# Graph layer on one core: the node products interleaved with the counts of round 0, the bias as one matmul

**Trace summary.** How to read it: one execution, slowest core, us unless ns; L and a number is a source line. 1 busy time by engine, 2 the same in 40 slices (tenths; PEclk the granted TensorE clock), 3 DMA queues, 4 the chain that set the end, 5 groups by cost and what they waited for, 6 DMA issues and landing times.

```text
span 764.8 us, 22839 instructions
## 1 busy us (share of the span) xinstructions
PE 674.9 (88%) x9327; PEld 601.6 (79%) x9327; DVE 609.7 (80%) x1156; ACT 459.3 (60%) x952; POOL 267.2 (35%) x196
## 2 busy tenths in 40 slices
PE   3699757797988888999999998998999999998995
PEld 3466656687887877898899897797898898898895
DVE  7732849686999967888898897887998998998982
ACT  3044539774756555576666665565666667666772
POOL 2210400020143374653762745655455365200000
PEclk9999889898999999999999999999999999999998
DMA  6813391553447556477568258466566658545400
GB/s 188 272 60 117 77 232 36 152 179 131 143 136 255 170 172 202 146 252 216 178 201 268 78 169 283 128 218 194 194 206 219 190 187 261 189 165 195 139 15 18
DMA packets 81511, 130.58 MB, mean 171 GB/s; under 512 B 12100, under 2 KB 25126, under 8 KB 81303
## 3 DMA queue, kind: packets, MB, share of 16 engines
q1 hardware_dynamic: 73230, 115.79, 47.0%
q0 software_dynamic: 7200, 12.39, 6.0%
q10 hardware_dynamic: 974, 0.90, 0.5%
HBM read 125.80 MB, written 3.23 MB: 169 GB/s over the span
## 4 chain that ended last, share of the span: by engine, by line
PE 52%; DVE 8%; issue 4%; ACT 2%; DMA 1%; DVEq 0%; POOL 0%; POOLq 0%
PE x_ps L777 27%; PE count_ps L764 11%; PE win_ps L659 10%; DVE key_hot L919 2%; PE win_ps L666 2%; DVE row_hot L919 2%; PE misc_ps L789 1%; DMA x_gathered<-in_x_dram,x_index 1%; DVE onehot L885 1%; ACT counts L1491 1%; ACT counts L1496 0%; DVE y L970 0%; DVE sums_e L909 0%; DVEq L896 0%; DVE stats L991 0%
## 5 line engine op out<-in xcount | busy, mean ns | idle before, releaser
L777 PE MATMUL x_ps<-x_parts,counts 128*125 128x256 f32 x2254 | 393.4, 302 | 10.0 <-ACT counts L1496 7.8
L1499 ACT CAST counts<-count_ps 128x490 fp32r<-128x490 f32 x552 | 320.7, 604 | 123.0 <-PE count_ps L764 115.9
L777 PEld LDWEIGHTS x_ps<-x_parts,counts 128*125 128x125 f32 x2254 | 301.4, 190 | 13.6 <-ACT counts L1496 11.1
L600 POOL DMA_INDIRECT x_gathered<-in_x_dram,x_index x144 | 211.7, 1470 | 237.5 <-PE count_ps L764 223.4
L764 PE MATMUL count_ps<-key_hot,row_hot 125*128 125x98 bf16 x2875 | 217.7, 210 | 22.2 <-ACT counts L1499 12.7
L919 DVE TENSOR_TENSOR row_hot<-iota_bf,row 125x3200 bf16<-125x3200 bf16 x115 | 209.2, 1819 | 23.8 <-PE count_ps L764 15.6
L764 PEld LDWEIGHTS count_ps<-key_hot,row_hot 125*128 125x128 bf16 x2875 | 150.6, 99 | 53.2 <-ACT counts L1499 14.4
L919 DVE TENSOR_TENSOR key_hot<-iota_bf,key 125x2500 bf16<-125x2500 bf16 x115 | 167.2, 1454 | 0.0
L659 PE MATMUL win_ps<-edges,onehot 128*32 128x128 f32 x3232 | 117.8, 285 | 17.2 <-DMA edges<-in_edge_attr_dram 7.8
L659 PEld LDWEIGHTS win_ps<-edges,onehot 128*32 128x32 f32 x3232 | 92.9, 114 | 35.3 <-issue 28.3
L909 DVE TENSOR_TENSOR sums_e<-sums_e,win_ps 128x128 f32 x110 | 31.7, 288 | 98.6 <-PE win_ps L666 66.3
(11 more groups left out here) (204 smaller groups left out, 435.7 us busy)
## 6 DMA issues: line engine op xcount, KB each, us to landing
edges<-in_edge_attr_dram SPq DMA_DIRECT2D x101, 1024.0 KB
resid<-in_x_dram SPq DMA_DIRECT2D x25, 125.0 KB
out_dram<-y SPq DMA_DIRECT2D x25, 125.0 KB
x_gathered<-in_x_dram,x_index POOLq DMA_INDIRECT x144
region<-in_dst_dram ACTq DMA_DIRECT2D x1, 768.0 KB
win_src<-in_src_dram,clipped_int POOLq DMA_INDIRECT x23
x_index<-in_src_dram SPq DMA_DIRECT2D x9, 8.0 KB, 6.1
region<-in_L_gnn_W_node_dram SPq DMA_DIRECT2D x1, 64.0 KB
```

Source lines behind the costliest of these rows:

```text
L600: pool.indirect_dma_start(out=x_gathered[:, i, :], out_offset=None, in_=x[:, :], in_offset=bass.IndirectOffsetOnAxis(ap=x_index[:, k, i:i ...
L777: mm = pe.matmul(x_ps[m % 2][0:PB, h * 2 * D:(h + 1) * 2 * D], counts[h][:, b, :], x_parts[:, b, :, :].rearrange("p k d -> p (k d)"), star ...
L1499: ins = act.copy(counts[h][:, :, at - h * PB:at - h * PB + FILL * 2], nodes)
```

**Old kernel.**

| what | value |
|---|---|
| time, median | 766.24 us |
| profiled execution, its own time | 766.58 us |
| its span in the trace | 764.8 us |
| PE busy | 674.9 us (88%) |
| DVE busy | 609.7 us (80%) |
| ACT busy | 459.3 us (60%) |

**Computes.**

```python
# x (6250,128), edge_attr (206250,128); src, dst (206250,), dst ascending
h = x @ W_node.T + b_node
e = edge_attr @ W_edge.T + b_edge
msg = (h[src] + e) @ W_msg.T + b_msg
s = segment_sum(msg, dst)                     # one sum per node
deg = segment_sum(ones, dst)
out = layernorm(x + s / maximum(deg, 1)[:, None])
```

**Patch.** The keys of round 0 are turned ahead of the weight products, and its first hots are made right after the weights are copied. The 15 chunk steps, all in the lead slots before, are laid out anew: steps 0 to 4 in the lead, steps 5 to 14 one behind each of the first ten fills of round 0. The chunks then have two banks of their own in turn (`x_ps[0]` and the third count bank), and the first 14 fills use the other two count banks. The bias of a chunk, a float32 matmul with a row of ones, becomes one fp32r matmul with 33 rows, of which row 0 is the high part of the bias, row 32 the rest, and the others zero. The counts that start the two large searches of dst go to another bank, and some VectorE and GpSimd work of the lead changes order.

```diff
-    X_STEPS = [range(0, 4), range(4, 8), range(8, 11), range(11, 13), range(13, XCHUNKS + 2)]
+    X_LEAD = [range(0), range(0, 2), range(2, 3), range(3, 4), range(4, 5)]
+    X_LATE = 5
+    EARLY_FILLS = XCHUNKS + 2 - X_LATE + 4
         def chunk_bank(c):
-            return count_ps[(c + 2) % COUNT_BANKS]
+            return (x_ps[0], count_ps[COUNT_BANKS - 1])[c % 2]
+
+        def fill_bank(fill):
+            return count_ps[fill % 2 if fill < EARLY_FILLS else fill % COUNT_BANKS]
...
 # TensorE, make_x(c)
-                if c >= COUNT_BANKS:
-                    pe.wait_ge(x_lo_ready, c - COUNT_BANKS + 1)
+                if c == 0:
+                    pe.wait_ge(count_taken, NEAR)
+                    pe.wait_ge(bias_split, 1)
+                if c >= 2:
+                    pe.wait_ge(x_lo_ready, c - 1)
-                pe.matmul(bank[:, 0:n * D].rearrange("p (b d) -> p b d", d=D), ones[0:1, :],
-                          bias_row[0:1, :].rearrange("p (b d) -> p b d", b=1).to_broadcast([1, n, D]), start=True, stop=False)
+                pe.matmul(bank[:, 0:n * D].rearrange("p (b d) -> p b d", d=D), two_rows[0:33, :],
+                          bias_parts[0:33, :].rearrange("p (b d) -> p b d", b=1).to_broadcast([33, n, D]), start=True, stop=False)
...
 # TensorE, count_fill(g, f)
-                if fill >= COUNT_BANKS:
+                if fill < EARLY_FILLS:
+                    if fill >= 2:
+                        pe.wait_ge(bank_moved, fill - 1)
+                elif fill == EARLY_FILLS:
+                    pe.wait_ge(x_lo_ready, XCHUNKS)
+                else:
                     pe.wait_ge(bank_moved, fill - COUNT_BANKS + 1)
-                else:
-                    pe.wait_ge(x_lo_ready, XCHUNKS - COUNT_BANKS + 1 + fill)
...
 # TensorE, the slots
+                    for i in X_LEAD[t]:
+                        x_step(i)
                     place_windows(u)
                     if t == 0:
                         pe.wait_ge(count_taken, 2)
                         count_blocks(2)
                         turn_weights()
+                        turn_keys(0)
                         make_weights()
-                    if t == 1:
-                        turn_keys(0)
-                    for i in X_STEPS[t]:
-                        x_step(i)
...
                     count_fill(g, f)
                     at = s * FILLS + f
+                    if X_LATE + g * FILLS + f < XCHUNKS + 2:
+                        x_step(X_LATE + g * FILLS + f)
...
 # VectorE, the slots
                 if t == 1:
+                    copy_weights()
                     begin_near(2)
-                    copy_weights()
+                    split_bias()
+                    make_hots(0)
+                    find_near(1)
                     block_counts(3)
-                    check_sorted()
-                    make_keys(0)
...
                 if u == 0:
+                    make_keys(0)
                     dve.wait_ge(wm_turned, 1)
...
-                if u == 1:
-                    find_near(1)
-                    make_hots(0)
+                if u == 2:
+                    check_sorted()
...
 # ScalarE, the slots
                 if u < LEAD:
                     t = blocks_at[u][0]
+                    if t == 0:
+                        spread_keys(0)
                     if t == 1:
-                        spread_keys(0)
-                    for i in X_STEPS[t]:
+                        take_bias()
+                    for i in X_LEAD[t]:
                         x_step(i)
...
                     move_bank(g * FILLS + f)
+                    if X_LATE + g * FILLS + f < XCHUNKS + 2:
+                        x_step(X_LATE + g * FILLS + f)
```

More of the change, by code:

```diff
@@ L155, in gnn_layer @@
     pool_loads = sorted([(ROUND_FILLS * (m - 3) + 10, 0, m) for m in range(NEAR, ROUNDS)] + [(x_fill[k][i], 1, k * TILES + i) for k in range(XBLOCKS) for i in range(TILES)])
-    X_STEPS = [range(0, 4), range(4, 8), range(8, 11), range(11, 13), range(13, XCHUNKS + 2)]
+    X_LEAD = [range(0), range(0, 2), range(2, 3), range(3, 4), range(4, 5)]
+    X_LATE = 5
+    EARLY_FILLS = XCHUNKS + 2 - X_LATE + 4
+    assert EARLY_FILLS == SPLIT + 2 and EARLY_FILLS % 2 == 0 and EARLY_FILLS % COUNT_BANKS == COUNT_BANKS - 1
     with ExitStack() as ctx:
@@ L212, in gnn_layer @@
         key_hot = sb("key_hot", [P, 2, BATCH, KPAD], BF16)
+        two_rows = sb("two_rows", [64, P], F32R)
+        bias_parts = sb("bias_parts", [64, D], F32R)
         row4 = sb("row4", [P, 2, PB, 4], BF16)
@@ L364, in gnn_layer @@
         weights_ready = sem("weights_ready")
+        bias_high = sem("bias_high")
+        bias_split = sem("bias_split")
         early_done = sem("early_done")
@@ L444, in chunk_bank, with count_col @@
         def chunk_bank(c):
-            return count_ps[(c + 2) % COUNT_BANKS]
+            return (x_ps[0], count_ps[COUNT_BANKS - 1])[c % 2]
+        def fill_bank(fill):
+            return count_ps[fill % 2 if fill < EARLY_FILLS else fill % COUNT_BANKS]
         def window(k, i):
             return max(0, LOWEST[k][0] * i + LOWEST[k][1]), HIGHEST[k][0] * i + HIGHEST[k][1]
+        def count_col(k):
+            return x_ps[0][0:PB, k:k + 1] if k < NEAR else misc_ps[0:PB, FIN - JOBS + k - NEAR:FIN - JOBS + k - NEAR + 1]
         block = ctx.enter_context(nc.Block())
@@ L585, in _ @@
             load_near(1)
+            load_near(2)
             load_window(1)
-            load_near(2)
             load_job(0)
@@ L623, in count_blocks @@
                 pe.wait_ge(before_ready, k + 1)
+                if k >= NEAR:
+                    free_misc()
+                    misc_counts[0] = k + 1
                 for j in range(TILES):
-                    mm = pe.matmul(x_ps[0][0:PB, k:k + 1], before_hot[k][0:NS, j, :], ones_bf[0:NS, 0:1], start=(j == 0), stop=(j == TILES - 1))
+                    mm = pe.matmul(count_col(k), before_hot[k][0:NS, j, :], ones_bf[0:NS, 0:1], start=(j == 0), stop=(j == TILES - 1))
                 mm.then_inc(counted, 1)
+            misc_slots, misc_degrees, misc_counts = [0], [0], [0]
+            turns, ends = [0], [0]
             count_blocks(0)
@@ L743, in free_misc @@
                     pe.wait_ge(deg_copied, 1)
-            misc_slots, misc_degrees = [0], [0]
-            turns, ends = [0], [0]
+                if misc_counts[0] > 0:
+                    pe.wait_ge(count_taken, misc_counts[0])
             def turn_keys(m):
@@ L758, in count_fill @@
                 fill = g * FILLS + f
-                if fill >= COUNT_BANKS:
+                if fill < EARLY_FILLS:
[4 more added lines that the diff above has]
+                else:
                     pe.wait_ge(bank_moved, fill - COUNT_BANKS + 1)
-                else:
-                    pe.wait_ge(x_lo_ready, XCHUNKS - COUNT_BANKS + 1 + fill)
                 for k in range(FILL):
-                    mm = pe.matmul(count_ps[fill % COUNT_BANKS][:, k * KEYS:(k + 1) * KEYS], row_hot[0:WE, g % 2, f * FILL + k, :],
+                    mm = pe.matmul(fill_bank(fill)[:, k * KEYS:(k + 1) * KEYS], row_hot[0:WE, g % 2, f * FILL + k, :],
                                    key_hot[0:WE, g % 2, f * FILL + k, 0:KEYS], start=True, stop=True)
@@ L772, in apply_counts @@
                         pe.wait_ge(x_lo_ready, XCHUNKS)
-                        pe.wait_ge(count_taken, NEAR + JOBS)
                     if m >= 2 and h == 0:
@@ L1015, in begin_near @@
                 dve.wait_ge(counted, r + 1)
-                link(dve.tensor_scalar(near_base[r][:, 0:1], x_ps[0][0:PB, r:r + 1], float(BLOCK), -float(BLOCK), ALU.mult, ALU.add))
+                link(dve.tensor_scalar(near_base[r][:, 0:1], count_col(r), float(BLOCK), -float(BLOCK), ALU.mult, ALU.add))
                 dve.sem_inc(count_taken, 1)
@@ L1022, in begin_job @@
                 dve.wait_ge(counted, NEAR + k + 1)
-                link(dve.tensor_scalar(job_base[k][:, 0:1], x_ps[0][0:PB, NEAR + k:NEAR + k + 1], float(BLOCK), -float(BLOCK), ALU.mult, ALU.add))
+                link(dve.tensor_scalar(job_base[k][:, 0:1], count_col(NEAR + k), float(BLOCK), -float(BLOCK), ALU.mult, ALU.add))
                 dve.sem_inc(count_taken, 1)
@@ L1147, in copy_weights, with split_bias @@
                 dve.sem_inc(weights_ready, 1)
+            def split_bias():
+                dve.wait_ge(bias_high, 2)
+                dve.tensor_tensor(bias_parts[32:33, :], bias_row[32:33, :], bias_parts[32:33, :], ALU.subtract).then_inc(bias_split, 1)
             dve.memset(zero_col[:, :], 0.0).then_inc(zero_ready, 1)
@@ L1159, in _ @@
             dve.tensor_scalar(minus_ident[:, :], iota_f[:, :], iota_p[:, 0:1], -1.0, ALU.is_equal, ALU.mult).then_inc(ident_ready, 1)
+            dve.tensor_scalar(two_rows[:, :], iota_f[0:64, :], 0.0, 1.0, ALU.mult, ALU.add)
+            link(dve.tensor_scalar(bias_parts[:, :], iota_f[0:64, 0:D], 0.0, None, ALU.mult))
```

(8 more changed lines are left out.)

**Predicted.** The prediction took TensorE to set the pace in the lead. Fill 10 coming 6 us earlier and 6 to 7 us less waiting for edges gave about 12.7 us, so 753.5 us, between 743 and 762.

**Outcome.** Change in run time: -3.3%.

The changed kernel takes 743.82 us (median of ten; 739.64 to 748.44) against 768.59 us for the kernel before (median of ten): ratio 0.9674, 95% interval 0.9638 to 0.9711. That is 3.3% faster, about 25 us; the forecast was 753.5 us, in a range of 743 to 762, so the time lies at the lower edge of the range. The profiled execution took 741.84 us, its span is 740.0 us.

The account below looks back on a forecast made before the run.

Parts of the forecast that it names:

- one term of the sum: Lead and round 0: about 5 us of idle time filled against some 7 us given back on two banks.
- The bias as one fp32r matmul: TensorE's chunk steps: one pass over 512 columns saves 0.6 to 0.8 us a chunk, 8 to 10 us over 13 chunks.
- The new order in the lead: Ten chunk steps put into the 13.7 us of round 0: perhaps 5 us of idle time filled, some 7 us given back.
- idle time that is filled: TensorE in round 0, partly idle while fills wait for hots and VectorE's searches: perhaps 5 us filled by ten steps.
- the exchange with ScalarE on two banks: Each step waits for ScalarE's last copy; late steps come every 2.8 us, not 2.0: some 7 us given back.
- The wait for edges: Downstream, a window waits 7.84 us; loads come earlier against the same later use, so most goes: another 6 to 7 us.
- fill 10: Round 0 on TensorE: placed at 94.21 us before the change, expected near 88, 6 us earlier.
- The strongest way to end slower: Keys ahead of weights hold the lead, exchange takes 4 us a step: fill 10 near 102, 774 us; slower by over 2% 0.05.

**Why the prediction was right or wrong.**

The forecast was 753.5 us, 12.7 us below 766.24; measured were 743.82 us against 768.59, about 25 us less. The direction and the two places of the gain were right; one term of the sum had the wrong sign, so the gain was twice the forecast and the time came out at the lower edge of the range. The outcome, faster by over 2%, had been given a chance of 0.37 and not the largest one.

The main cause is threefold, and all of it lies in the first 120 us: a shorter bias pass (9.4 us), a layout that keeps TensorE busier (6 us) and a wait for edges that is gone (8 us). From round 4 on the two kernels run nearly level, 23.8 us apart there and 24.9 at the end.

- The bias as one fp32r matmul: 9.4 us. The forecast said 8 to 10 us over 13 chunks. With the new bias alone the chunk step fell from 2.81 to 2.18 us and the one-hot matrices of rounds 0, 1 and 4 came 9.4 to 9.8 us earlier. Right, though not by the step alone: 13 times 0.63 us make 8.2, and the first two chunks, whose matmuls ran slower (the products 2.08 us each, 1.16 later), fell from 9.97 us together to 5.74. The Trainium skill ("FP8 and Floating Point Precision", TensorE Precision Notes) has true FP32 as four passes through the array. The rows show no factor of four: the bias held TensorE 1.05 us in float32 and 0.40 to 0.43 us in fp32r, about 2.5 to 1, with whatever comes around the passes.
- The new order in the lead (the stretch of slots ahead of round 0) and in round 0: 6 us. The forecast gave 5 us for idle time that is filled and took back 7 us for the exchange with ScalarE on two banks, 2 us lost in sum. This is the step that failed. With the order alone, and the old bias, the fourth set of one-hot matrices came 6.3 us earlier. The late chunk step, one behind each of the first ten fills, did take 2.8 us, as forecast, but the comparison was wrong: beside 2.18 us of plain step it holds a fill (about 0.23 us of TensorE), which the stretch behind it no longer has to do, and 0.33 us of waiting. The waits for ScalarE's copy came to 2.4 us in all, not 7. The other side was larger: from the end of the weight products to fill 12 TensorE's idle time fell from 7.0 to 4.0 us, and its busy time from 56.8 to 44.1 us, 3.3 us more than the bias explains. Part of the 3.3 us goes with the clock: before, the granted clock was 0.75 over 80.5 to 94.2 us, where TensorE stood idle between fills (2.49 us at once), and after it was 1.00 from 51 to 90 us; a pair of windows took 2.80 us before in that stretch and 1.95 after, one of the counts for the searches 1.83 and 1.04. No run tried the idle time and the clock apart.
- The wait for edges: 8 us. The forecast expected most of a wait of 7.84 us to go, 6 to 7 us; 8.2 us came. That the size came so close is luck, for its reason was wrong. It said that the loads come earlier against the same later use; but the load came 13.9 us earlier and its use 22.5, so that it had 17.4 us before and under 9 us after. What went away is its company: two indirect fetches of dst of about 1.1 MB together. They start from counts that stand behind the second and the seventh fill of round 0 in TensorE's order; the new order spreads these fills out, and the fetches now start about 26 and 19 us earlier. With these two fetches alone held back to the edge loads, a wait of 5.42 us returned, the gain in round 1 fell from 23.9 to 16.1 us, and the kernel took 0.980 of the time before (0.970 to 0.991) and not 0.967.

By the traces the parts add up: 14.6 us with the order alone (6 and 8 us) and 9.4 us with the bias alone make 24.0, and both together gave 23.8 us at round 4. The measured times say it less sharply: the order alone is 1.8% faster (1.0 to 2.5) and the bias alone 0.8% (0.4 to 1.2), 2.6% in sum where the whole change gave 3.3%.

The forecast also read a row wrongly: the three fills at 94.21 us are fills 12 to 14, fill 10 was at 92.55. Fill 12 came at 79.73 after the change, 14.5 us earlier, where the forecast had 6 us for this point. The strongest way to end slower, keys that hold the lead, cost little: the first chunk was turned at 34.20 instead of 31.18 us, 3 us, while the window ahead of it (1.93 us) was done meanwhile.

**What to carry to other kernels.**

When work is moved into the gaps of another stage, price the exchange by its waits alone: whatever useful work the longer step now holds must be taken off the stage that it left. Before a wait for a DMA is put down to late issue, compare its time from issue to use with other loads of the same size; here the load with 17.4 us was the late one and the one with under 9 us was in time, and what to move was the traffic beside it. An early stage that runs one step behind the other also sets when every transfer that hangs on its results starts, so moving it can lift a wait much later.

**What the runs showed of the hardware.**

- A full DMA share does not mean the same rate: at a share of 1.02 the engines moved 237 GB/s with indirect fetches and 16-byte pieces among the edge loads, at 1.01 they moved 330 GB/s with the fetches out of the way and such pieces still there. The smaller of the two fetches itself landed 16.3 us after its issue in the mixed stretch and 6.2 us in the quiet one. The DMA summaries of the two kernels (84 to 112 us before, 58 to 86 us after; the last column is us from issue to landing):

```profile
x_gathered<-in_dst_dram,job_idx POOLq DMA_INDIRECT x1, 16.3
```

```profile
x_gathered<-in_dst_dram,job_idx POOLq DMA_INDIRECT x1, 6.2
```

  This agrees with the Trainium skill ("DMA: Bandwidth & Descriptors", Issuing engines are not separate DMA queues): transfers issued from GpSimd and from SyncE run on the same 16 engines and interleave.
- A wait for a transfer cost more than itself. With the fetches held back, the wait was 5.42 us and the hots behind it were 7.8 us later than in the changed kernel. TensorE was idle in the wait; from 92 to 95 us the granted clock was 0.50, the lower level (1.2 GHz), and the window after the wait took 1.94 us where the one before it took 1.08. The windows view of that kernel:

```profile
89.00:92.00 3.00, 0.00 (x0) 0.00 (x0) 0.51 (x1) 0.00 (x0) 0.00 (x0) 0.71 1.06 244
92.00:95.00 3.00, 2.72 (x39) 2.37 (x40) 0.00 (x0) 0.49 (x2) 0.00 (x0) 0.50 0.87 229
```
